# Attention output with its inner dimension on partitions in the gating stage, and earlier loads

**Trace summary.** The page is one execution under the profiler, slowest core; times in us unless marked ns, Lnnn a source line. Parts: engine busy times, 40 slices in busy tenths (PEclk is TensorE's granted clock), DMA queues, the critical chain, the costliest instruction groups (busy, mean ns, idle before and its releaser), DMA issues. The chain is left out here.

```text
span 1384.0 us, 22621 instructions
## 1 busy us (share of the span) xinstructions
PE 1256.4 (91%) x7861; PEld 631.0 (46%) x7861; DVE 1129.5 (82%) x2666; ACT 783.3 (57%) x1114; POOL 275.1 (20%) x382
## 2 busy tenths in 40 slices
PE   7958999999999999999999999999578649999996
PEld 4533133333333333233333333332367549999996
DVE  7958999899898998898999999990287638888886
ACT  3533066676666766666767666668255535445442
POOL 3325001201201101101111111111234411111121
PEclk9987599999999999999999999999898869999998
DMA  5587072112112212212202301001546323433330
GB/s 180 174 165 152 6 87 52 45 49 52 56 38 52 64 29 52 70 24 52 81 12 52 89 5 36 16 8 30 172 160 238 113 73 97 147 117 107 99 104 21
DMA packets 98928, 109.93 MB, mean 79 GB/s; under 512 B 15868, under 2 KB 85631, under 8 KB 98816
## 3 DMA queue, kind: packets, MB, share of 16 engines
q1 hardware_dynamic: 95232, 100.03, 27.4%
q0 software_dynamic: 3584, 8.47, 1.7%
HBM read 74.43 MB, written 39.99 MB: 83 GB/s over the span
## 5 line engine op out<-in xcount | busy, mean ns | idle before, releaser
L547 ACT ACTIVATE probs<-scores 128x1024 f32<-128x1024 f32 (+3 forms) x640 | 539.4, 896 | 294.4 <-PE scores L390 294.0
L650 DVE TENSOR_REDUCE part_max<-ring 128x1 f32<-128x512 f32 x768 | 478.5, 685 | 25.0 <-PE ring L428 24.5
L428 PE MATMUL ring<-k_stack,q_stack 96*128 96x512 bf16 (+3 forms) x1280 | 401.7, 363 | 10.7 <-DMA k_stack<-pieces_d 3.4
L390 PE MATMUL scores<-q_stack,k_stack 99*128 99x512 bf16 (+3 forms) x1280 | 339.8, 350 | 9.9 <-DMA q_stack<-max_rows 7.3
L410 PE MATMUL out_p<-probs,v_s 128*17 128x512 f32 (+3 forms) x2560 | 296.2, 535 | 0.5 <-POOL probs L715 0.3
L428 PEld LDWEIGHTS ring<-k_stack,q_stack 96*128 96x128 bf16 x1280 | 114.1, 97 | 309.8 <-DVE part_max L650 148.2
L644 DVE CUSTOM_DVE_ANT_0 scratch<-ring,mask_s 128x384 f32<-128x384 f32 (+2 forms) x384 | 196.6, 554 | 34.2 <-PE ring L428 31.1
L390 PEld LDWEIGHTS scores<-q_stack,k_stack 99*128 99x128 bf16 x1280 | 112.8, 98 | 184.7 <-issue 57.7
L715 POOL TENSOR_SCALAR_AFFINE_SELECT probs<-probs 128x512 f32<-128x512 f32 x128 | 81.5, 637 | 396.2 <-ACT probs L547 380.2
L1410 PE MATMUL psY<-w_hi,h_hi 128*128 128x256 f32 x320 | 90.8, 284 | 0.0
L1444 ACT ACTIVATE h_whole<-psH,b_s 128x384 f32<-128x384 f32 (+1 forms) x128 | 67.1, 529 | 40.5 <-PE psH L1391 33.4
(11 more groups left out here) (119 smaller groups left out, 1414.4 us busy)
## 6 DMA issues: line engine op xcount, KB each, us to landing
w_whole<-w SPq DMA_DIRECT2D x16, 1024.0 KB, 7.5
q_stack<-pieces_d SPq DMA_DIRECT2D x168, 64.0 KB, 3.0
k_stack<-pieces_d SPq DMA_DIRECT2D x168, 64.0 KB, 3.1
o_d<-o_s SPq DMA_DIRECT2D x32, 256.0 KB, 2.3
p_o<-o_d SPq DMA_DIRECT2D x8, 1024.0 KB
slots_d<-no_row SPq DMA_DIRECT2D x8, 650.0 KB, 6.1
xe<-slots_d SPq DMA_DIRECT2D x8, 650.0 KB
xin<-x SPq DMA_DIRECT2D x8, 512.0 KB, 4.9
```

The source lines that it names most:

```text
L390: last = nc.tensor.matmul(scores[p][:, hh, off:CHUNK], k_stack[i][0:KROWS, kb // TPC, j, kb % TPC * P:(kb % TPC + 1) * P], q_stack[i][0:KR ...
L428: last = nc.tensor.matmul(slot[:, h * w:(h + 1) * w], q_stack[i][0:SROWS, qt // TPC, j + h, qt % TPC * P:(qt % TPC + 1) * P], k_stack[i][0 ...
L547: nc.scalar.activation(probs[n % NPROB][:, 2 * p:2 * p + 2, off:CHUNK], scores[p][:, :, off:CHUNK], ACT.Exp, scale=SCALE).then_inc(exp_don ...
L650: nc.vector.tensor_reduce(part_max[:, qt, j, t:t + 1], ring[m % 3][:, 0:w], axis=AX.X, op=ALU.max).then_inc(ring_read, 1)
```

**Starting point.**

| what | before |
|---|---|
| median of 3 runs | 1386.02 us (1384.81 to 1389.22) |
| the profiled execution | 1386.13 us, its span 1384.0 us |
| busy TensorE, VectorE, ScalarE | 91%, 82%, 57% of the span |
| 0 to 90 us (projection): VectorE busy, DMA share | 76.53 us, 0.62 |
| 90 to 100 us: TensorE busy, DMA share | 0.00 us, 1.14 |
| 980 to 985 us: TensorE busy, DMA share | 0.00 us, 0.93 |
| 1060 to 1080 us (gating): TensorE, VectorE, ScalarE busy | 15.50, 14.63, 10.53 us |
| 1110 to 1120 us: TensorE, VectorE busy | 0.00, 0.00 us |

**Reference program.**

```python
x = L0_attn_x                                   # [2, 2048, 256] f32
x = _layernorm(x + attn(x))                     # 16 heads of 16, rotary q and k, causal softmax,
                                                # y = softmax(q k / 4) v; y @ W_proj + b_proj
x = _layernorm(x + ffn(x))
# ffn: logits = tokens @ gate_w.T; probs = softmax; one expert of 8 per token, capacity 640,
#      ans = prob * (relu(t @ w1[e] + b1[e]) @ w2[e] + b2[e]), 0 for tokens over capacity
```

**Modification.** The gating stage loads y with partition p holding inner rows 2p and 2p+1, in the layout that the projection takes as its left operand, and multiplies it by inverted denominators spread over partitions. These are gathered from `o_d`, inverted once for each batch, stored to `rd_d` and loaded with each head's row repeated on eight partitions. Both turns of the output go. Tiles of the stage's first needs are allocated beside the attention stage (`GateTensors`) and loaded in its last unit. The order of work in the gating stage is written anew. In the projection stage, the first unit's keys and queries are loaded at other times.

```diff
+            def load_first_keys(row_groups):
+                for r in row_groups:
+                    sp.dma_start(k_stack[0][r * HS:(r + 1) * HS], load_d[0, TERMS[r][1], 1, 0]...)
+            def load_first_queries(c, loaded):
+                for r in range(NTERM):
+                    sp.dma_start(q_stack[0][r * HS:(r + 1) * HS, c],
+                                 load_d[0, TERMS[r][0], 0, 0, :, :, c * CHUNK:(c + 1) * CHUNK]).then_inc(loaded, 16)
...
             for n in range(CHUNKS):
                 if n + 2 < CHUNKS:
                     load_x(n + 2)
-                for piece, side in ((0, 0), (0, 1), (1, 0), (2, 0)):
+                for side in range(2):
                     for g in (2 * side, 2 * side + 1):
+                        store_piece(n, 0, g)
+                if n == NCH:
+                    for i in range(2):
+                        sp.wait_ge(pieces_stored[i], PIECE_DMAS * NCH // 2)
+                    load_first_keys(range(0, NTERM // 2))
+                if n == NCH + 1:
+                    load_first_keys(range(NTERM // 2, NTERM))
+                if n == NCH + 2:
+                    load_first_queries(NCH - 1, first_loaded)
+                for piece in (1, 2):
+                    for g in (0, 1):
                         store_piece(n, piece, g)
                 for piece in (1, 2):
                     for g in (2, 3):
                         store_piece(n, piece, g)
-                if n == NCH:
-                    for i in range(2):
-                        sp.wait_ge(pieces_stored[i], PIECE_DMAS * NCH // 2)
-                    load_first_unit(range(0, NTERM // 2))
-                if n == NCH + 1:
-                    load_first_unit(range(NTERM // 2, NTERM))
...
+            def spread_denominators():
+                sp.wait_ge(den_inverted, 1)
+                for n in range(NCH):
+                    sp.dma_start(gate_srcs["rden_to"][n], held.den[0][:, n, :]).then_inc(rden_stored, 16)
+                sp.wait_ge(rden_stored, 16 * NCH)
+                for n in range(2):
+                    sp.dma_start(held.rden[n][:], gate_srcs["rden"][n]).then_inc(loaded[n], 16)
+            def load_for_gate():
+                for i in range(2):
+                    sp.wait_ge(o_stored[i], 1 + 16 * NG * NCH // 2)
+                for n in range(NCH):
+                    sp.dma_start(held.den[0][:, n, :], gate_srcs["den"][n]).then_inc(den_loaded, 16)
+                for n in range(2):
+                    sp.dma_start(held.y_raw[n][:].rearrange("p k q -> p (k q)"), gate_srcs["y"][n]).then_inc(loaded[n], 16)
+                    sp.dma_start(held.x_s[n][:], gate_srcs["x"][n]).then_inc(loaded[n], 16)
+                for dst, name in held.constants:
+                    sp.dma_start(dst[:], gate_srcs[name]).then_inc(w_loaded, 16)
...
+            for c in ORDER[1:]:
+                load_first_queries(c, first_queries_loaded[c])
             load_max(3, 0, 1)
...
             negate_maxima(0, UNITS, 0)
+            dve.wait_ge(gate_sems[2], 16 * NCH)
+            nc.vector.reciprocal(held.den[0][:], held.den[0][:]).then_inc(gate_sems[3], 1)
...
+            for n in range(NCH):
+                sp.dma_start(den[1][:, n, :], gate_srcs["den"][NCH + n]).then_inc(den_loaded, 16)
             load_two_ahead(0, 0)
...
-            def turn_o(n, i, h, t):
...
-            def turn_y(n, t):
...
+            def project(n):
+                pe.wait_ge(yT_ready, n + 1)
+                for t in range(TPC):
+                    if n:
+                        pe.wait_ge(res_ready, 1 + TPC * (n - 1) + t + 1)
+                    for kt in range(KT):
+                        last = nc.tensor.matmul(psC[t][:, 0:C], yT[n % 2][:, kt, t * P:(t + 1) * P], wproj_s[:, kt, :],
+                                                start=(kt == 0), stop=(kt == KT - 1))
+                    last.then_inc(projected, 1)
...
+            project(0)
+            project(1)
+            for n in range(NC3):
+                turn_x1(n, n % 2)
+                gate_logits(n)
+                if n + 2 < NC3:
+                    project(n + 2)
+                rank_chunk(n)
...
+            for n in range(NC3):
+                copy_x1T(n)
+                second_root(n, n % 2)
+                if n + 1 < NC3:
+                    first_root(n + 1, 1 - n % 2)
+                exponentials(n)
+                plain_rows(n, n % 2, n // 2, range(TPC))
...
-                nc.vector.reciprocal(rden[t % 2][:], heads[:, :, HS]).then_inc(den_ready, 1)
-                dve.wait_ge(den_ready, m + 1)
-                nc.vector.tensor_tensor(y_s[t % 2][:], heads[:, :, 0:HS],
-                                        rden[t % 2][:].unsqueeze(2).to_broadcast([P, H, HS]),
+                nc.vector.tensor_tensor(yT[n % 2][:], y_raw[n % 2][:],
+                                        rden[n % 2][:].unsqueeze(1).to_broadcast([P, KT, CHUNK]),
...
+            normalise(0)
+            normalise(1)
+            invert_denominators(1)
+            for t in range(TPC):
+                residual(0, 0, t)
+            norm_chunk(0, 0, 0)
+            for n in range(1, NC3):
+                i = n % 2
+                for t in range(TPC):
+                    residual(n, i, t)
+                if n + 1 < NC3:
+                    normalise(n + 1)
                 norm_plain(n - 1, 1 - i)
                 choose(n - 1)
-                residual(n, i, 3)
-                if not last:
-                    normalise(n + 1, 1)
-                norm_chunk(n, i, h)
+                norm_chunk(n, i, n // 2)
                 place(n - 1, 1 - i)
```

More of the change, by code:

```diff
@@ L69 @@
 NQT = T // P
+DENW = CHUNK * H // P
 NPROB = 4
@@ L121, with __init__, sb @@
 PLAN = max_plan()
+class GateTensors:
+    def __init__(self, nc, kept):
+        def sb(name, shape, dt=F32):
+            return kept.enter_context(nc.sbuf_tensor(name, shape, dt, side="right"))
+        self.wproj_s = sb("wproj_s", [P, KT, C])
+        self.bproj_s = sb("bproj_s", [P, C])
+        self.bv_s = sb("bv_s", [P, KT, P])
+        self.gate_s = sb("gate_s", [P, KT, E])
+        self.id_s = sb("p3_id", [P, P])
+        self.before_s = sb("before_s", [P, P], BF16)
+        self.ones_s = sb("ones_s", [P, P], BF16)
+        self.prefer_s = sb("prefer_s", [P, TPC, E])
+        self.slot_base_s = sb("slot_base_s", [P, TPC, E])
+        self.token_s = sb("token_s", [P, TPC])
+        self.y_raw = [sb(f"y_raw{i}", [P, KT, CHUNK]) for i in range(2)]
+        self.rden = [sb(f"rden{i}", [P, CHUNK]) for i in range(2)]
+        self.den = [sb(f"den{b}", [P, NCH, DENW]) for b in range(B)]
+        self.x_s = [sb(f"p3_x{i}", [P, TPC, C]) for i in range(2)]
+        self.constants = ((self.id_s, "ident"), (self.wproj_s, "wproj"), (self.bv_s, "bv"), (self.bproj_s, "bproj"),
+                          (self.gate_s, "gate"), (self.before_s, "before"), (self.ones_s, "ones16"),
+                          (self.prefer_s, "prefer"), (self.slot_base_s, "slot_base"), (self.token_s, "tok0"))
 def project_and_attend(nc, x, wqk, wv, bqk, rope_cos, rope_sin, ident, store_d, load_d, causal, o_d, no_rows,
-                       slots_d):
+                       slots_d, kept, gate_srcs, gate_sems):
     with ExitStack() as ctx:
@@ L147, in project_and_attend @@
         bqk_s = sb("bqk_s", [P, QKG])
[L148 to L151, removed]
         with ExitStack() as early:
@@ L160, in project_and_attend @@
             roped_s = [sb(f"roped_s{i}", [P, QKG, CHUNK], own=early) for i in range(2)]
-            hi = [sb("hi0", [P, QKG, CHUNK], BF16, own=early), hi1]
+            hi = [sb(f"hi{i}", [P, QKG, CHUNK], BF16, own=early) for i in range(2)]
+            rest_s = [sb(f"rest_s{i}", [P, QKG, CHUNK], own=early) for i in range(2)]
+            mid = [sb(f"mid{i}", [P, QKG, CHUNK], BF16, own=early) for i in range(2)]
+            low = [sb(f"low{i}", [P, QKG, CHUNK], BF16, own=early) for i in range(2)]
             psP = ps("psP", [P, QKG, CHUNK], own=early)
@@ L176, in project_and_attend @@
         first_loaded = sem("first_unit_loaded")
+        first_queries_loaded = [sem(f"first_queries{c}_loaded") for c in range(NCH - 1)]
         v_ones_set = sem("v_ones_set")
@@ L231, in store_piece @@
                              tile[n % 2][:, g, :]).then_inc(pieces_stored[n % 2], 16)
-            def load_first_unit(row_groups):
+            def load_first_keys(row_groups):
                 for r in row_groups:
[L235 to L238, removed]
+                    sp.dma_start(k_stack[0][r * HS:(r + 1) * HS], load_d[0, TERMS[r][1], 1, 0].rearrange(
+                        "d j (c t) -> d c j t", t=CHUNK)).then_inc(first_loaded, 16)
+            def load_first_queries(c, loaded):
+                for r in range(NTERM):
+                    sp.dma_start(q_stack[0][r * HS:(r + 1) * HS, c],
+                                 load_d[0, TERMS[r][0], 0, 0, :, :, c * CHUNK:(c + 1) * CHUNK]).then_inc(loaded, 16)
```

(162 more changed lines are left out.)

52 lines of the change are left out of this document (9 added, 43 removed).

**Outcome.** Run time went down by 2.4%.

| | before | after |
|---|---|---|
| median | 1385.41 us (4 runs, 1383.26 to 1389.22) | 1352.18 us (4 runs, 1350.51 to 1353.85) |
| ratio, 95% interval | | 0.9757 (0.9731 to 0.9783), 33.7 us of 1385.4 |
| profiled span | 1384.0 us | 1348.6 us |
| busy TensorE, VectorE, ScalarE | 91%, 82%, 57% | 92%, 84%, 57% |

What follows compares the result with a forecast made beforehand. Three places, bounded differently: TensorE's wait for x in projection; storing, loading and first turns at gating's start; VectorE, nearly, in steady gating. Gains 10 + 12 + 18 = 40 us, so 1346 us, range 1329 to 1364.

Steps and rivals of the forecast that it cites:

- Projection stage: Projection stage: with fewer loads ahead of x's last chunk, 10 of TensorE's 14 us of standing come back.
- the feared return as a wait for keys: Projection stage: the stacks must land all the same, so some of the 10 us may return as waiting for keys.
- Start of the gating stage: From last attention output copy to first residual add: early loads and no turns leave about 8 of 20 us, gaining 12.
- Steady gating stage: Steady gating: VectorE nearly the bound; less work and fewer waits for TensorE give 18 us of 27 to 30.
- the way to the other side: Gating: half clock makes TensorE's project products the chain; key wait returns, start's 12 us eaten; 1392 us; slower 0.03.

**Why the forecast sum held and one term did not.**

The forecast was 1346 us, made of 10 us in the projection stage, 12 us at the start of the gating stage and 18 us in its steady part; 1352.18 us were measured, 33.7 us less than before instead of 40. That the sum came out near is in part luck: the first stage gave 16.5 us, 6.5 more than forecast, which made up for part of the 10 that the third lacked.

**The main cause of the gain is that loads come earlier.** With the new order of the first unit's key and query loads alone, in the otherwise old kernel, attention's first output came 15.6 us earlier and the kernel took 1375.52 us instead of 1387.11. With the whole change but the gating stage's early loads undone, it took 1379.95 us: by the ratios only 7.6 of 33.7 us were left. So the layout without turns, with its loads at the stage's start, is by itself no gain in the order that was tried. It needs its denominators inverted, stored and loaded again, 8.1 us in series (from 983.07 to 991.21 us in that run, behind all other loads), and with all of it moved into the last attention unit it pays. A better order at the stage's start, with the inversion ahead of the bias sum and the constants ahead of the second chunk, and early loads for the old layout were not tried.

**Projection stage: mechanism right, size too small.** The 10 us were part of the 14.18 us for which TensorE stood waiting for the last x chunk behind six loads of keys and queries. That wait fell to 0.93 us, about what the chunk before it waits (1.14), and the feared return as a wait for keys did not come: the old kernel's own 3.41 us for keys went as well. Together that is 16.7 us. The old kernel also ran on at the lower clock after its stand (a granted 0.71 while eight products took 5.03 us; the new kernel's take 3.60), and 3.6 us went back to a longer wait for the last values of v (4.87 us instead of 1.29): 15.6 us at that point, 16.5 by attention's first output.

**Start of the gating stage: mechanism right, size too large, 8.2 instead of 12 us.** No load is waited for any more, as forecast. For what would be left, the sum had reckoned about 8 us: the store's landing, the bias product, one addition to x and a wait for the second batch's denominators. What was left took 11.93 us. The sum had no term for VectorE's first two multiplications, which took 4.50 us together, where later ones take 1.23 each; they ran beside GpSimd's two additions, which took 6.39 instead of 4.67 us. And what the second batch's denominators cost was no wait but their inversion, 1.74 us ahead of the first residual add. With GpSimd's additions taken away the two multiplications took 2.35 us and the start was 2.0 us shorter (9.95 instead of 11.93 us).

**Steady gating stage: this step failed, about 8 us instead of 18.** It said that VectorE is nearly the bound, so that work taken from it and waits for TensorE taken away shorten every chunk. Both were taken away: its waits for TensorE at the residual and at the gate's logits fell from 19.3 to 2.4 us, and 21.1 us of work became 11.9. Yet the period in mid-stage stayed at 13.6 us (13.5 before), because a new cycle through TensorE had been built. In the old order the product of a chunk is split into tiles among the turns and the ranks do not stand behind all of it. In the new one VectorE's multiplication releases the whole next chunk's product, the ranks come behind that, the slots need the ranks, and the next chunk's residuals stand behind the slots in VectorE's order. With four residuals (4.25 us), the multiplication (1.23), the product (6.4), the ranks and what follows them (about 1.5) this cycle is 13.4 us, and shortening VectorE's work that runs beside the product gives nothing. Of the 8 us that the stage did gain, the first chunk gave 3.6 and the last ones 3.5. The product was that long because the granted clock of this stretch is 0.76 in the mean, between the levels of 1.2 and 2.4 GHz, where the busier TensorE of the old kernel had 0.87: 552 ns per product instead of 430. The forecast had named this, the half clock making the projection the chain, as the way to the other side; in part it came about, in the steady stage, but it did not take the start's gain. How much of the third term the clock took by itself in the whole change was not run.

The runs show the parts of that. A second hold-up lies beside the product: one VectorE instruction of 32 columns is busy for 14.9 us in all, as it ends only with GpSimd's addition of the bias to x. Taking that addition away, which freed VectorE of 13.3 us, gave nothing (1355.71 us against 1352.18). Making the ranks amid the product as well gave 10.3 us (1345.41). Making the ranks amid the product alone, with the addition in place, gave 3.6 us by the ratios (1348.93). And in the kernel without the addition and in the old order of the ranks, keeping TensorE busy with useless products gave 8.7 us by the ratios (1344.91), with the wait for the ranks down from 10.8 to 4.5 us.

**What to carry to other kernels.**

When work is taken from an engine, draw the cycle from one chunk to the next through all engines, with the orders of instructions, before counting the saving: the engine with the least idle time may not be the one that sets the period. Ask of each load what stands ahead of it in its queue, and of each new layout what serial preparation it needs; hiding that preparation in the stage before can be worth more than the layout itself. Of two hold-ups that lie side by side one can test as worthless alone, as GpSimd's addition did here; take both away before dropping either.

**What the runs showed of the hardware.**

- A VectorE product of 32 columns with both inputs in SBUF, 0.19 us by itself, took 2.86 to 2.87 us in each of five chunks beside a GpSimd addition of two SBUF tiles, and ended with it (in the first of them at 997.20 and 997.14 us). The Trainium skill (SBUF — State Buffer, "Who interferes with whom") says that a VectorE instruction with two SBUF inputs contends with a GpSimd instruction that reads SBUF. The trace agrees: with the addition gone it took 0.198 us in the mean.
- TensorE with less work ran slower: with the turns gone, the granted clock in mid-stage fell from 0.87 to 0.76, and with 40 useless products added to the kernel without the addition it was 1.00 and 0.83 in two stretches where it had been 0.76 and 0.75 (and 0.74 in the stretch behind them).
- One 4 KB load of maxima in mid-attention came later in some profiled runs than in others: 8.8 us between two output copies in two of the kernels, 12.1 to 14.0 us in the others. What decides it was not found, and with one profile of each kernel it is not shown whether it changes from run to run of one kernel.
